# Two-block adaLN transformer: the engines' orders around the two waves of layer 0's routed tiles re-made, register loads without assertions, layer 1's weights asked for sooner

**Profile.** The page is one execution under the profiler, slowest core; times in us unless marked ns, Lnnn a source line. Parts: engine busy times, 40 slices in busy tenths (PEclk is TensorE's granted clock), DMA queues, the critical chain, the costliest instruction groups (busy, mean ns, idle before and its releaser), DMA issues.

```text
span 598.1 us, 8609 instructions
## 1 busy us (share of the span) xinstructions
PE 431.6 (72%) x2336; PEld 293.3 (49%) x2336; DVE 329.3 (55%) x954; ACT 293.7 (49%) x889; POOL 228.6 (38%) x276
## 2 busy tenths in 40 slices
PE   8979671459782977335740275879979899999996
PEld 6756551347671855222310132334334388878784
DVE  5645570314450474155740156587877677787774
ACT  4434240226350543228361065669969565657552
POOL 3112127200270433024441822325325188566564
PEclk9969787678895888755655555555555599999998
DMA  7870001101231333530266005545302054344441
GB/s 224 245 255 1 1 1 53 35 15 49 61 97 57 91 88 87 116 65 24 77 101 96 9 14 149 87 110 91 85 10 81 19 143 122 107 127 120 132 145 45
DMA packets 62664, 51.34 MB, mean 86 GB/s; under 512 B 7589, under 2 KB 53622, under 8 KB 62490
## 3 DMA queue, kind: packets, MB, share of 16 engines
q1 hardware_dynamic: 60570, 46.60, 30.5%
q0 software_dynamic: 2048, 4.20, 2.4%
HBM read 36.27 MB, written 14.50 MB: 85 GB/s over the span
## 4 chain that ended last, share of the span: by engine, by line
PE 37%; DVE 13%; issue 9%; POOL 8%; DMA 6%; ACT 6%; SPq 3%; DVEq 1%; POOLq 0%; ACTq 0%
PE P L1460 5%; PE P L1461 5%; PE P L1462 5%; POOL expert_rows L500 4%; ACT EX L1399 4%; PE P L1827 4%; PE P L1817 3%; SPq L387 3%; PE P L1595 3%; DMA tmp<-in_L_ffn_sw_gate 3%; DVE nm L1099 3%; PE P L1653 3%; PE P L1670 2%; DMA expert_rows<-yg 2%; DVE SC L717 1%
## 5 line engine op out<-in xcount | busy, mean ns | idle before, releaser
L1399 ACT ACTIVATE EX<-P,nm 128x256 f32<-128x256 f32 x256 | 117.3, 493 | 93.2 <-DVE nm L1099 93.2
L1099 DVE TENSOR_REDUCE nm<-P 128x4 f32<-128x1024 f32 x64 | 78.0, 1221 | 56.1 <-PE P L1817 55.9
L1827 PE MATMUL P<-EX,qs 128*32 128x256 f32 x512 | 67.2, 623 | 26.5 <-DVE O L1114 16.3
L574 POOL TENSOR_TENSOR hidl<-tmp,hidh 128x512 fp32r<-128x512 f32 x52 | 67.2, 1295 | 42.6 <-ACT hidh L1350 42.4
L1817 PE MATMUL P<-VS,KS 24*128 24x256 f32 x256 | 52.5, 488 | 34.1 <-DMA KS<-kv_parts 29.4
L1817 PEld LDWEIGHTS P<-VS,KS 24*128 24x128 f32 x256 | 33.4, 304 | 77.9 <-ACT EX L1399 31.4
L609 POOL TENSOR_TENSOR qs<-qT,rz 128x128 f32<-128x128 f32 x64 | 24.4, 403 | 96.3 <-DVE rz L1107 96.3
L1399 ACT ACTIVATION_READ_ACCUMULATOR EX<-P,nm 128x1 f32 x256 | 57.8, 226 | 0.0
L500 POOL DMA_INDIRECT expert_rows<-SC,dest x32 | 31.0, 968 | 63.1 <-DVE dest L808 53.9
L853 DVE TENSOR_TENSOR hb<-P,B 128x256 f32<-128x256 f32 x46 | 19.4, 423 | 54.5 <-PE P L1653 54.5
L513 POOL DMA_INDIRECT G<-expert_rows,dest x32 | 31.4, 982 | 46.7 <-DMA expert_rows<-yg 38.4
(11 more groups left out here) (186 smaller groups left out, 875.7 us busy)
## 6 DMA issues: line engine op xcount, KB each, us to landing
G<-gate_rows SPq DMA_DIRECT2D x24, 256.0 KB, 3.3
kv_parts<-kvs SPq DMA_DIRECT2D x16, 256.0 KB, 2.8
VS<-kv_parts SPq DMA_DIRECT2D x48, 64.0 KB
KS<-kv_parts SPq DMA_DIRECT2D x48, 64.0 KB
expert_rows<-WT SPq DMA_DIRECT2D x2, 1472.0 KB, 9.2
xg<-expert_rows SPq DMA_DIRECT2D x46, 64.0 KB
expert_rows<-yg SPq DMA_DIRECT2D x46, 64.0 KB
G<-gate_rows SPq DMA_DIRECT2D x8, 224.0 KB, 3.1
```

What stands on the lines that cost most here:

```text
L574: nc.gpsimd.tensor_tensor(hidl[:, u % 3, :], source, hidh[:, u % 3, :].bitcast(fp32), ALU.subtract).then_inc(s["low_ready"], 1)
L1099: v.tensor_reduce(nm1[:, g % 4, 2 * h:2 * h + 2, :], P[:, bank:bank + 2, :].rearrange("p j (h s) -> p (j h) s", h=2), AX.X, ALU.max, negat ...
L1399: last = sc.activation(ex1(g, j)[:, h * S:(h + 1) * S], P[:, bank_s1(g, j), h * S:(h + 1) * S], ACT.Exp, bias=nm1[:, g % 4, j, h:h + 1], a ...
L1827: last = mm(P[32 * j:32 * j + 32, BANK_C1, 0:S], qs4[:, g % 2, j, h, :, :].rearrange("p r d -> p (r d)"), ex1(g, j)[:, h * S:(h + 1) * S], ...
```

**Timings so far.**

| what | before |
|---|---|
| median of 3 runs | 597.1 us (596.52 to 606.22) |
| the profiled execution: its time / its span | 599.93 us / 598.1 us |
| PE busy | 431.6 us (72%) |
| DVE busy | 329.3 us (55%) |
| ACT busy | 293.7 us (49%) |
| POOL busy | 228.6 us (38%) |
| chain that ended last: PE / DVE / issue / POOL / DMA / ACT | 37 / 13 / 9 / 8 / 6 / 6% |
| granted TensorE clock, mean | 0.738 |

**Task.**

```python
h = _layernorm(x, axis=-1) * (1 + cb) + sb
flat = h.reshape(T, d)
router_probs = jax.nn.softmax(flat @ router_w + router_b, axis=-1)
topk_probs, topk_idx = jax.lax.top_k(router_probs, 2)
weights = jnp.zeros_like(router_probs).at[jnp.arange(T)[:, None], topk_idx].add(topk_probs)
sh = jax.nn.gelu(flat @ sw1 + sb1, approximate=False)
shared_out = sh @ sw2 + sb2
h1 = jax.nn.gelu(jnp.einsum('td,edh->teh', flat, rw1) + rb1[None], approximate=False)
expert_out = jnp.einsum('teh,ehd->ted', h1, rw2) + rb2[None]
x = x + gb * (shared_out + jnp.einsum('ted,te->td', expert_out, weights))
# layer 1: the same norms, attention of 16 heads of 8 features, then SwiGLU experts
out = attention1(h)            # k v^T softmax, times q, for each batch and head
x = x + ga * out
x = x + gb * (sum_of_two_of_eight_swiglu_experts(h) + sigmoid_gate * shared_swiglu(h))
```

**Patch.**

- GpSimd: `root(1, 3)`, which pair 3's layer norm needs, stands inside the first wave's scatter, behind its first tile, and no longer behind the whole scatter. `combine(1)` is GpSimd's, ahead of the attention's loop (it was VectorE's). `clear(0)`, which lets layer 1's first weights be loaded, stands right behind the second scatter.
- VectorE, TensorE, ScalarE: routing, ranks, destinations and shared experts of pairs 2 and 3 all stand ahead of the tiles' loop and no longer inside it. Rows and ranks use PSUM banks of their own for the second wave.
- The 23 register values of a wave are loaded without run-time assertions on their bounds (TensorE and VectorE).
- SP: the first stage of layer 1's weights (`load_experts_1(0)`) is asked for ahead of pair 1's keys and values, the third stage one step later.
- In the attention, keys and values of pairs 1, 2, 3 are made at g = 4, 5 / 11, 12 / 16, 17 (they were at 3, 4 / 9, 10 / 13, 14), their norms move accordingly, and `combine(2)`, `combine(3)` stand at g = 4 and 8 (4 and 7). `combine(0)` is at tile 12 of the second wave (14).

```diff
@@ sync
+            load_experts_1(0)
             kv_store(1)
             kv_load(1)
-            load_experts_1(0)
             attention_out(0)
...
+            attention_out(3)
             load_experts_1(2)
-            attention_out(3)
@@ gpsimd, scatter(w)
                 for t in range(TPW):
+                    if w == 0 and t == 1:
+                        root(1, 3)
                     for k in range(2):
                         nc.gpsimd.indirect_dma_start(scratch["xe"][w], ...
@@ gpsimd, program
             scatter(0)
-            root(1, 3)
             scatter(1)
+            clear(0)
             stored_tiles(0)
             for p in range(QPW):
                 for t in range(TPP):
                     for k in range(2):
                         gather(p, t, k)
-                if p == 0:
-                    root(2, 0)
+                    if p == 1 and t == 0:
+                        root(2, 0)
+            combine(1)
...
-            clear(0)
             for g in range(NG):
-                if g == 1:
+                if g == 0:
                     root(2, 1)
-                if g == 0:
                     stored_tiles(1)
...
-                if g in (4, 7):
-                    combine(2 + g // 7)
-                if g in (7, 11):
+                if g in (4, 8):
+                    combine(1 + g // 4)
+                if g in (6, 11):
                     root(2, 2 + g // 11)
@@ vector, wave_columns (the same on tensor)
                 return nc.values_load_multi_w_load_instructions(wcol[0:1, w, 0:TILES], [mybir.EngineType.DVE],
-                                                                min_val=0, max_val=E * H0)[1]
+                                                                min_val=0, max_val=E * H0,
+                                                                skip_runtime_bounds_check_because=COUNTED)[1]
@@ vector, program
+            ln_stats(1, 2)
+            context0(6)
+            destinations(0)
             context0(7)
-            ln_stats(1, 2)
             ln_apply(1, 2)
-            destinations(0)
             ln_stats(1, 3)
             ln_apply(1, 3)
...
+            router_logits(0, 3)
+            router_weights(0, 3, 0)
+            router_weights(0, 3, 1)
+            router_weights(0, 3, 2)
+            shared_experts(2)
+            destinations(1)
+            shared_experts(3)
             dve.wait_ge(s["ld_w1"], 16 * N_LD["ld_w1"])
             at = wave_columns(0)
@@ vector, tiles' loop
-                if w == 0:
-                    if i == 1:
-                        router_logits(0, 3)
-                    if i in (3, 4, 5):
-                        router_weights(0, 3, i - 3)
-                    if i == 7:
-                        shared_experts(2)
-                    if i == 11:
-                        destinations(1)
-                    if i == 13:
-                        shared_experts(3)
@@ vector, attention's loop
-            combine(1)
...
-                if g in (3, 4, 9, 10, 13, 14):
+                if g in (4, 5, 11, 12, 16, 17):
                     kv(...)
@@ tensor, program
+            rows_back(2)
+            weights_back(0, 2)
             shared_ups(3)
+            rows_back(3)
+            shared_down(2)
+            weights_back(0, 3)
+            ranks(1)
+            shared_down(3)
             at = {w: None for w in range(WAVES)}
             at[0] = wave_columns(0)
@@ tensor, tiles' loop
-                if w == 0:
-                    if i == 1:
-                        route(0, 3)
...
-                    if i == 10:
-                        ranks(1)
-                    if i == 12:
-                        shared_down(3)
@@ constants
+bank_rows = [6, 6, 5, 5]
+bank_rank = [6, 4]
-COMBINE_AT = 14
+COMBINE_AT = 12
+LATE = [1, 2, 3]
```

More of the change, by code:

```diff
@@ L202, in two_block_adaln @@
                  "su_ps", "su_ready", "sy_ps", "sy_read", "xg_ps", "xg_sb", "th_ps", "hb_ready", "hg_ready",
-                 "hgt_ps", "hgt_sb", "ty_ps", "ty_sb", "mixed", "combined"]
+                 "hgt_ps", "hgt_sb", "ty_ps", "ty_sb", "mixed", "combined", "combined0"]
         for k in range(4):
@@ L501, in scatter, with clear @@
                                                      SC[:, TPW * w + t, :], None).then_inc(scattered[w], 16)
+            def clear(w):
+                if w == 0:
+                    pool.wait_ge(s["sy_ps"], NP)
+                else:
+                    pool.wait_ge(s["w1_low"], 4 * w)
+                if w < 2:
+                    nc.gpsimd.memset(stage1[:, F1:FP], 0.0).then_inc(s["zeroed"], 1)
+                else:
+                    nc.gpsimd.memset(stage1[:, FP - D:FP], 0.0).then_inc(s["zeroed"], 1)
             def stored_tiles(w):
@@ L511, in gather @@
                 if p >= 2:
-                    pool.wait_ge(s["combined"], p - 1)
+                    pool.wait_ge(s[("combined0", "combined")[p - 2]], 1)
                 nc.gpsimd.indirect_dma_start(gath[:, p % 2, k, t * D:(t + 1) * D], None, scratch["xe"][w],
@@ L526, in combine @@
                                             ).then_inc(s["mixed"], 1)
-                pool.wait_ge(s["mixed"], 4 * (p - 2) + 2)
+                pool.wait_ge(s["mixed"], 4 * (p - 1) + 2)
                 nc.gpsimd.tensor_tensor(gath[:, p % 2, 0, :], gath[:, p % 2, 0, :], gath[:, p % 2, 1, :], ALU.add
                                         ).then_inc(s["mixed"], 1)
-                pool.wait_ge(s["mixed"], 4 * (p - 2) + 3)
+                pool.wait_ge(s["mixed"], 4 * (p - 1) + 3)
                 y = gath[:, p % 2, 0, :].rearrange("p (b t d) -> p b t d", t=TPB, d=D)
@@ L533, in combine @@
                 nc.gpsimd.tensor_tensor(y, y, g, ALU.mult).then_inc(s["mixed"], 1)
-                pool.wait_ge(s["mixed"], 4 * (p - 2) + 4)
+                pool.wait_ge(s["mixed"], 4 * (p - 1) + 4)
                 nc.gpsimd.tensor_tensor(X[:, ts, :], X[:, ts, :],
@@ L575, in low_part, with split @@
                                         ).then_inc(s["low_ready"], 1)
-            def clear(w):
-                if w == 0:
-                    pool.wait_ge(s["sy_ps"], NP)
+            def split(w, q):
+                pool.wait_ge(s["stage_loaded"], 16 * (2, 4, 7)[w])
+                if w == 0 and q == 0:
                     pool.wait_ge(s["ty_ps"], WAVES * TILES)
                     pool.wait_ge(s["hb_ready"], WAVES * TILES)
[L584 to L593, removed]
                 c = slice(q * FP // 4, (q + 1) * FP // 4)
@@ L692, in ln_stats @@
                     dve.wait_ge(s["x0_ready"], 2 * p + (1 if half == 0 else 2))
-                if k == 2 and p >= 2:
-                    dve.wait_ge(s["combined"], p + 1)
+                if k == 2 and p >= 1:
+                    dve.wait_ge(s["combined"], p)
                 if k == 3:
@@ L793, in destinations @@
                     dve.wait_ge(s["ld_b"], 16 * N_LD["ld_b"])
-                ranks = P[:, SIDE, 0:TPW * E].rearrange("p (t e) -> p t e", e=E)
-                count = P[:, SIDE, TPW * E:(TPW + 1) * E]
+                ranks = P[:, bank_rank[w], 0:TPW * E].rearrange("p (t e) -> p t e", e=E)
+                count = P[:, bank_rank[w], TPW * E:(TPW + 1) * E]
                 link(v.tensor_tensor(over[:, :, :], count.unsqueeze(2).broadcast_to([128, E, E]),
@@ L844, in combine @@
                                 gath[:, p % 2, 0, :].rearrange("p (t d) -> p t d", d=D), ALU.add
-                                ).then_inc(s["combined"], 1)
-                dve.wait_ge(s["combined"], p + 1)
+                                ).then_inc(s["combined0"], 1)
+                dve.wait_ge(s["combined0"], 1)
             def bias(n, at):
@@ L1026, in _ @@
             context0(3)
+            ln_stats(1, 1)
             maxima0(6)
@@ L1030, in _ @@
             values(3)
-            ln_stats(1, 1)
+            ln_apply(1, 1)
+            context0(4)
+            maxima0(7)
             router_weights(0, 0, 0)
@@ L1034, in _ @@
             router_weights(0, 0, 2)
-            context0(4)
-            maxima0(7)
-            ln_apply(1, 1)
+            router_logits(0, 1)
             context0(5)
-            router_logits(0, 1)
-            context0(6)
             router_weights(0, 1, 0)
@@ L1043, in _ @@
             router_weights(0, 1, 2)
+            ln_stats(1, 2)
+            context0(6)
+            destinations(0)
             context0(7)
-            ln_stats(1, 2)
             ln_apply(1, 2)
-            destinations(0)
             ln_stats(1, 3)
             ln_apply(1, 3)
+            shared_experts(0)
             router_logits(0, 2)
-            shared_experts(0)
+            shared_experts(1)
             router_weights(0, 2, 0)
@@ L1054, in _ @@
             router_weights(0, 2, 2)
-            shared_experts(1)
+            router_logits(0, 3)
[5 more added lines that the diff above has]
+            shared_experts(3)
             dve.wait_ge(s["ld_w1"], 16 * N_LD["ld_w1"])
@@ L1080, in _ @@
```

(70 more changed lines are left out.)

**Predicted.** It took the order in GpSimd's program, not any engine's work, as the bound around the waves. From 597 us it took 35 (waves: 39 less 4 for optimism) and 10 (attention), giving 552 us, range 535 to 573.

**After the run.** The edit saved 9.9% of the run time.

The changed kernel takes 546.04 us (median of 10 executions, 535.82 to 553.93) beside 598.24 us of the kernel before on the same chip (596.52 to 606.22). By these medians the changed kernel takes 0.913 of the time before. The ratio used from here on is 0.901, 95% interval 0.896 to 0.906 (some 59 of 598 us): it compares only the executions of each kernel within 1.5% of its fastest, since the changed kernel's lie further apart than those of the kernel before.

What follows compares the result with a forecast made beforehand.

Steps and rivals of the forecast that it cites:

- The pause under the scatter: During GpSimd's first scatter: TensorE busy 2.50 of 19 us because pair 3's root runs behind it; moved, following work overlaps.
- The first bias: Ahead of the first wave's tiles: root near 91 us, routing ended near 117 us, first bias near 121, not 131.85 us.
- an optimistic chain: Around the waves: 4 us taken off the 39 us gain in case the routing chain was forecast too optimistically.
- the rival: Routing ahead of the tiles keeps the first wave from starting before 135 us, leaving some 20 us of the wave's gain.
- The first wave's tiles: Layer 0's first wave: undisturbed tiles come every 1.27 us, so 23 take 30 us and end near 151 us.
- The second scatter: GpSimd's scatter of the second wave: no longer waits for tile 11, starts near 114 us, over by 137 us.
- The register loads: Ahead of each wave's tiles: without assertions some 4 us instead of 9, and 3 us instead of 6.89.
- The attention: Layer 1's first weights, asked for before, end GpSimd's 19.80 us wait; part becomes the keys' and values': 10 us gained.
- The other half of the forecast: In the attention: pair 1's keys and values come one group later, and part of GpSimd's pause for weights becomes theirs.
- strongest way to the other side: Three later key/value sets cost about 7 us each, 21 in all, and the first wave starts late: 598 us; no separate chance.

**Why the prediction was right, and where its sizes were off.**

**What made the gain.** The main cause is the order of work around the two waves of layer 0's routed tiles, above all in GpSimd's program. Pair 3's root, one instruction of 1.06 us that VectorE and TensorE wait for, stood behind 16 indirect DMAs that take GpSimd 20 us; the second wave's routing stood between the tiles of the first instead of in that pause, and its destinations behind twelve of them. Both undone singly on the changed kernel put the second wave's tiles back by 18.8 us (the root) and 18.5 us (the routing between the tiles); the root moved alone in the kernel before makes it 0.963 as long (0.955 to 0.972). In the profiles the second wave's tiles go on at 140.78 us where they went on at 193.71, 52.9 us of the 64.9 us of span; the attention gave 13.7 us, the other stretches -1.7 us.

**The pause under the scatter.** The prediction said that TensorE and VectorE stood still for the root while GpSimd scattered, and that the routing would fill that time. It did: over 21 us of the first scatter TensorE is busy 17.86 us instead of 4.50.

**The first bias: right in kind, its size off.** 121 us was forecast and 109.19 measured, and this is the term that was mis-sized. The sum kept the first scatter at its old start, so the root was to run near 91 us and ran at 80.48; the destinations of the first wave now stand ahead of other work and the ranks' matmuls ahead of the shared experts, and the scatter starts at 77.96 us instead of 88.21, 10.3 us earlier. The routing behind it ended near 107 us, not 117. The 4 us taken off for an optimistic chain had no counterpart, and the routing ahead of the tiles did not keep the first wave from starting before 135 us, as the rival had it.

**The first wave's tiles: right.** 23 tiles at the undisturbed pace were to take 30 us; they took 29.99. With the routing put back between them and nothing else changed they took some 52 us, of which 4.84 were a wait for the second wave's rows: the larger share of what the move is worth is that the tiles no longer carry that work.

**The second scatter.** Forecast from 114 to 137 us, measured from 105.46 to 126 us, off by the same early start. It is hidden under the first wave's tiles, as forecast.

**The register loads: right in kind, cheaper than assumed.** 4 us and 3 us were assumed for the loads without assertions; the pauses are 1.86 us (before: 8.57) and 1.60 us (before: 6.89). With the assertions alone put back they were 8.26 and 8.2 us, and the span grew by 13.5 us. They were not the main cause, but at 23 values on two engines and twice on the path they are worth more than their few instructions suggest.

**The attention.** 10 us were forecast, 13.7 measured. The reason given holds: with the weights asked for behind the keys again and nothing else changed, GpSimd waits 27.14 us for them and the attention takes 201.6 us instead of 184.7. The other half of the forecast, that part of the pause becomes the keys', shows in the waits (48.4 us instead of 29.4), but with the side work back at its old groups the waits for keys fell to 34.8 us and the kernel's time did not move by what can be told (0.895, interval 0.886 to 0.903, beside 0.901, 0.896 to 0.906). The prediction's strongest way to the other side, some 7 us for each of the three later sets and 21 us in all, was not borne out: by the two intervals the old groups would save 12 us at most (0.886 to 0.906).

**The sum.** 45 us were forecast (552 us); measured were 52 us between the medians (546.04), 59 us by the ratio and 64.9 us of span. Up to the second wave's tiles 35 us were forecast and 52.9 us came in the profiles. That 552 lies only 6 us from the median is in part luck: the terms were some 20 us too small beside the profiles, and the changed kernel's wide spread (535.82 to 553.93 us) puts its median 11 us above the profiled execution. At the head of the second wave the parts undone one by one cost 12.7 us (assertions), 18.8 us (root) and 18.5 us (routing), 50.0 of the 52.9 us; with the 10.3 us of the first scatter's earlier start they come to more than was gained. So they overlap, and no experiment here separates that. The earlier start of the first scatter was read from the traces alone; no kernel undid it, nor the second pair's combine on GpSimd instead of VectorE, nor the earlier clearing of the buffer for layer 1's weights.

On GpSimd's side the Trainium skill, "DMA: Bandwidth & Descriptors", section "SWDGE vs HWDGE vs iDMA", says that the descriptors of DMAs issued from GpSimd are computed in software on that engine. The trace agrees in so far as GpSimd is busy with each issue: most indirect DMAs of 128 rows take it 0.95 to 0.96 us, one every 1.26 us. The root stood behind all 16 in its program.

**What to carry to other kernels.**

Look in a profile for a stretch where the big engines are idle and one slow engine works through a list, and ask which short instruction further down its program the others wait for: put it between the list's entries. Work that stands between the steps of a later stage can go into such a pause, even if that stage starts later for it: here the first tiles come 4.6 us later for it and the second wave 18.5 us sooner. Loads of run-time values stop an engine for as long as they take; leave checks out of them where the values are known by construction, and look at the pause, not at the instruction count.

**What was not expected of the hardware.**

The price of a pause goes beyond the pause. The two matmuls of a tile's up product take 0.60 us in the flow, in the rows of TensorE in order of time. Behind the 1.97 us of idle TensorE in the changed kernel they took 0.69 us and the next tile's 1.06 us, at a granted clock of 0.61 from 141 to 144 us, before they were back at 0.60; behind 8.59 us with the assertions back they took 1.22 us. Busy time by stretch of the kernel with the assertions back (PE, PEld, DVE, ACT, POOL, granted clock, DMA share, GB/s), in the pause, behind it, and later:

```profile
145.00:153.00 8.00, 0.00 (x0) 0.00 (x0) 0.10 (x1) 0.26 (x2) 0.00 (x0) 0.70 0.10 26
153.00:158.00 5.00, 4.53 (x17) 3.97 (x18) 1.14 (x3) 1.47 (x5) 0.00 (x0) 0.50 0.07 21
...
165.00:170.00 5.00, 5.00 (x38) 4.20 (x36) 2.81 (x8) 3.49 (x13) 3.78 (x5) 1.00 0.54 140
```

After TensorE had stood still for 8.59 us the granted clock was 0.50, the 1.2 GHz level, and TensorE got through 17 matmuls in 5 us where it later got through 38 at 1.00, 2.4 GHz. The Trainium skill, "TensorE: Matmul & The Clock Gate", section "Part 1: The HAM clock gate", says that the clock is set by how busy the engine has been recently; these rows agree.

The same transfer, the 24 DMAs that bring the first pair's keys and values, took different times from the end of its last issue to TensorE's first use: 8.7 us before (252.06 to 260.75), 11.4 us in the changed kernel (198.79 to 210.20), 14.5 us with the root put back (221.67 to 236.22). The five stores of tiles behind it on the queue are stretched by the same 2.7 and 5.8 us. The rows are the sync engine's issues of the kernel before, of the changed one, and of that with the root put back; the second number is the time in which the five stores were issued:

```profile
252.11 9.55 SPq L366 DMA_DIRECT2D expert_rows<-yg  x5
```

```profile
198.83 12.27 SPq L366 DMA_DIRECT2D expert_rows<-yg  x5
```

```profile
221.71 15.39 SPq L366 DMA_DIRECT2D expert_rows<-yg  x5
```

The longer transfer, 3.1 us beyond the changed kernel's, is part of the 7 us that the kernel with the root put back lost beyond its 18.8 us. Why the transfer's time differs, and whether it is also behind the changed kernel's wider spread (535.8 to 553.9 us), stays open.
